# Rows of softmax maxima turned by a store and a load through memory instead of TensorE products

**Profile.** The page is one execution under the profiler, slowest core; times in us unless marked ns, Lnnn a source line. Parts: engine busy times, 40 slices in busy tenths (PEclk is TensorE's granted clock), DMA queues, the critical chain, the costliest instruction groups (busy, mean ns, idle before and its releaser), DMA issues. The chain is left out here.

```text
span 6650.2 us, 99378 instructions
## 1 busy us (share of the span) xinstructions
PE 6487.5 (98%) x34052; PEld 2958.5 (44%) x34052; DVE 5304.7 (80%) x6956; ACT 2848.5 (43%) x3697; POOL 3565.3 (54%) x1883
## 2 busy tenths in 40 slices
PE   7999999999999999999799999999999999999899
PEld 3444444434444434444344444444444444444344
DVE  6667766667766667766699999999999999998787
ACT  3344433344433344434544444444444444444111
POOL 2455444455444455444567667666666766766000
PEclk9999999999999999999899999999999999999999
DMA  4222122221122221122222222222222222222677
GB/s 119 75 66 55 42 64 75 75 66 53 44 64 75 75 66 51 47 64 66 62 85 79 73 86 80 71 86 81 79 77 85 79 73 86 80 71 78 152 186 174
DMA packets 433689, 526.31 MB, mean 79 GB/s; under 512 B 232752, under 2 KB 333616, under 8 KB 433264
## 3 DMA queue, kind: packets, MB, share of 16 engines
q1 hardware_dynamic: 433264, 520.36, 27.5%
HBM read 305.30 MB, written 147.29 MB: 68 GB/s over the span
## 5 line engine op out<-in xcount | busy, mean ns | idle before, releaser
L389 POOL TENSOR_TENSOR a_base<-a_base,a_probs 128x1024 f32<-128x1024 f32 x512 | 1220.8, 2417 | 664.3 <-PE a_ps L523 600.9
L1047 POOL TENSOR_TENSOR c_z<-c_z 128x1024 f32<-128x1024 f32 (+1 forms) x512 | 1095.3, 2139 | 845.5 <-DVE c_z L1322 825.3
L715 DVE TENSOR_REDUCE a_max<-a_ps 128x1 f32<-128x512 f32 x2048 | 1329.0, 685 | 171.1 <-PE a_ps L429 167.9
L1110 PE MATMUL c_y<-c_u_hi,c_toe 128*128 128x512 f16 x3584 | 1359.7, 379 | 7.0 <-DVE c_z L1322 4.7
L1111 PE MATMUL c_y<-c_u_lo,c_toe 128*128 128x512 f16 x3584 | 1359.5, 379 | 0.0
L1112 PE MATMUL c_y<-c_u_hi,c_toe 128*128 128x512 f16 x3584 | 1359.2, 379 | 0.0
L634 ACT ACTIVATE a_probs<-a_score 128x1024 f32<-128x1024 f32 x768 | 773.0, 1024 | 458.1 <-PE a_score L511 427.5
L1322 DVE TENSOR_TENSOR c_z<-c_y,c_cT 128x512 f32<-128x512 f32 x1024 | 678.7, 681 | 178.3 <-PE c_y L1112 174.0
L1201 ACT ACTIVATE c_u_hi<-c_u 128x1024 f16<-128x1024 f32 x512 | 539.9, 1055 | 600.6 <-DVE c_u L1296 591.2
L1314 DVE TENSOR_TENSOR c_u_lo<-c_u,c_u_hi 128x1024 f16<-128x1024 f32 x512 | 760.3, 1494 | 3.0 <-ACT c_u_hi L1201 3.0
L429 PE MATMUL a_ps<-a_ks,a_qs 96*128 96x512 f16 x2048 | 747.2, 382 | 2.7 <-issue 0.6
(11 more groups left out here) (152 smaller groups left out, 9579.2 us busy)
## 6 DMA issues: line engine op xcount, KB each, us to landing
c_toe<-toeplitz_halves SPq DMA_DIRECT2D x64, 704.0 KB, 5.5
a_xin<-in_x SPq DMA_DIRECT2D x64, 512.0 KB, 5.3
a_xres<-in_x SPq DMA_DIRECT2D x32, 1024.0 KB, 5.8
a_qs<-a_qk_hi SPq DMA_DIRECT2D x512, 64.0 KB, 2.0
x_rows<-a_xres SPq DMA_DIRECT2D x32, 1024.0 KB, 4.4
c_xr<-x_rows SPq DMA_DIRECT2D x64, 512.0 KB, 7.1
c_cT<-in_ctx_T SPq DMA_DIRECT2D x64, 512.0 KB, 3.7
c_cr<-in_ctx SPq DMA_DIRECT2D x64, 512.0 KB, 5.2
```

Source lines behind the costliest of these rows:

```text
L389: nc.gpsimd.tensor_tensor(base[:, g % 2, heads, :], base[:, g % 2, heads, :], block_of(g, t)[:, heads, :], ALU.add).then_inc(added, 1)
L715: nc.vector.reduce_max(maxima[:, g % 2, chunk, c:c + 1], bank[:, :], AX_X).then_inc(freed, 1)
L1047: nc.gpsimd.tensor_tensor(zz[:, :, 0:width], zz[:, :, 0:width], zz[:, :, width:2 * width], ALU.add).then_inc(tree_step, 1)
L1110: nc.tensor.matmul(out[:, :], w_hi, hi[:, cols], start=first, stop=False, skip_group_check=True)
```

**Timings so far.**

- time before, median of 3 runs: 6654.9 us (6651.34 to 6656.62)
- profiled execution: its own time, its span: 6652.04 us, 6650.2 us
- TensorE (PE) busy: 6487.5 us, 98%
- VectorE (DVE) busy: 5304.7 us, 80%
- ScalarE (ACT) busy: 2848.5 us, 43%
- GpSimd (POOL) busy: 3565.3 us, 54%
- DMA packets, bytes, share of 16 engines on the kernel's queue: 433264, 520.36 MB, 27.5%
- stretch from 700 to 3300 us (attention): PE, DVE, ACT, POOL busy: 2530.63, 1778.34, 1123.44, 1295.36 us

**Task.**

```python
q = x @ Wq.T
k = x @ Wk.T
v = x @ Wv.T
qh = q.reshape(b, s, N_QUERY, N_HEAD, D_HEAD)      # 16, 512, 4, 8, 32
kh = k.reshape(b, s, N_HEAD, D_HEAD)
vh = v.reshape(b, s, N_HEAD, D_HEAD)
scores = jnp.einsum('bsqhd,bthd->bqhst', qh, kh) * scale
probs = jax.nn.softmax(scores, axis=-1)
a_dot = jnp.einsum('bqhst,bthd->bsqhd', probs, vh)
```

**Change tried.**

`max_rows` and `rows_out`'s use of a bank go, so a batch takes eight banks fewer from the rotation. VectorE scales the maxima as they stand (128 x 16, on all partitions) into `mrow`, now for group 0 after its copies of stage q6 and for group g + 1 at step 0 of group g (before: in v0, and at step 1). SyncE stores this tile elementwise, transposed, to a tensor in memory, `head_max`, of two slots of 16 x 128 half-precision numbers, waits for the store, and loads the slot as one row of 4 x 512 into `qs[96]`.

```diff
@@ -83,7 +83,7 @@
     mem_jobs = {qq: [("mem", qq, st) for st in range(NS)] for qq in range(3)}
     mixed = lambda a, b: [job for pair in zip(a, b) for job in pair]
     return {"q4": mixed(mem_jobs[0], max_jobs[0:4]), "q5": mixed(mem_jobs[1], max_jobs[4:8]), "q6": max_jobs[8:16],
-            "q7": mixed(mem_jobs[2], max_jobs[16:20]), "v0": max_jobs[20:22] + [("rows", 0)] + max_jobs[22:27],
+            "q7": mixed(mem_jobs[2], max_jobs[16:20]), "v0": max_jobs[20:27],
             "v1": max_jobs[27:32]}.get(stage, [])
 
 
@@ -95,13 +95,8 @@
             n += 1
             if job[0] == "mem":
                 at[f"am{job[1]}"] = n
-            elif job[0] == "rows":
-                at["rows", 0] = n
     for g in range(NG):
         for t in range(NS):
-            if t == 1 and g + 1 < NG:
-                n += 1
-                at["rows", g + 1] = n
             n += 4 * (g + 2 < NG)
             n += g == NG - 1
             at["am3"] = n
@@ -121,7 +116,7 @@
 CHUNKS = [4, 0, 1, 2, 3, 5]
 
 
-def attention_phase(nc, x, W_T, memory, memory_norm, memory_weight, k, ident, ident_in, k_pad, toeplitz, toe_done, x1, nb):
+def attention_phase(nc, x, W_T, memory, memory_norm, memory_weight, k, ident, ident_in, k_pad, toeplitz, toe_done, head_max, x1, nb):
 
     with ExitStack() as ctx:
         def sb(name, shape, dt=F32):
@@ -152,7 +147,7 @@
         mem = sb("a_mem", [P, 2, DKV + 1])
         ones = sb("a_ones", [P, DH])
         maxima = sb("a_max", [P, 2, 4, NS])
-        mrow = sb("a_mrow", [16, 2, P], F16)
+        mrow = sb("a_mrow", [P, 2, 4 * NS], F16)
         stats = sb("a_stats", [P, NS, 2, 6])
         mv = sb("a_mv", [P, NS, 2])
         veps = sb("a_veps", [P, NS])
@@ -184,6 +179,8 @@
         xn_lo_done = sem("a_xn_lo_done")
         xT_in = [sem(f"a_xT_in{i}") for i in range(2)]
         mem_in = sem("a_mem_in")
+        mrow_done = sem("a_mrow_done")
+        mrow_out = sem("a_mrow_out")
         k_in = sem("a_k_in")
         k_zero = sem("a_k_zero")
         k_step = sem("a_k_step")
@@ -270,6 +267,17 @@
             for st in range(NS):
                 turn(0, first_halves(st), st)
 
+            def turn_maxima(n):
+
+                sp.wait_ge(mrow_done, n + 1)
+                sp.dma_start(head_max[n % 2].rearrange("n p -> p n"), mrow[:, n % 2, :], allow_slow_non_contiguous=True).then_inc(mrow_out, 16)
+
+            def fetch_maxima(b, g):
+
+                sp.wait_ge(mrow_out, 16 * (b * NG + g + 1))
+                rows = head_max[g % 2].rearrange("(a j s) p -> a j (s p)", a=1, s=NS)
+                sp.dma_start(qs[3 * DH:3 * DH + 1, 4 * g:4 * g + 4, :], rows).then_inc(ms_in[g % 2], 16)
+
             def half_of(rows, part):
 
                 return rows.rearrange("(t p) d -> p t d", p=P)[:, :, part * (D // 2):(part + 1) * (D // 2)]
@@ -316,11 +324,11 @@
                     if n == 2:
                         load_residual(b, 1, has_prev)
                 for g in range(NG):
+                    turn_maxima(b * NG + g)
                     if g == 7 and has_next:
                         sp.wait_ge(pr_filled, (b + 1) * 12)
                         turn(b + 1, halves_of[0], 0)
-                    sp.wait_ge(freed, b * FILLS + AT["rows", g])
-                    sp.dma_start(qs[3 * DH:3 * DH + 1, 4 * g:4 * g + 4, :], mrow[:, g % 2, :]).then_inc(ms_in[g % 2], 16)
+                    fetch_maxima(b, g)
                     if g == 7 and has_next:
                         for st in range(1, NS):
                             turn(b + 1, halves_of[st % 2], st)
@@ -414,7 +422,6 @@
 
             def batch(b, has_prev, has_next):
                 f = Count(b * FILLS)
-                scored = {}
                 for i in range(2):
                     pe.wait_ge(xT_in[i], 16 * NS * (b + 1))
 
@@ -428,7 +435,6 @@
                     bank = fill(f)
                     nc.tensor.matmul(bank[:, :], qs[0:3 * DH, 4 * g + chunk, c * P:(c + 1) * P], ks[0:3 * DH, (g % 2) * 4 + chunk, :],
                                      start=True, stop=True).then_inc(filled, 1)
-                    scored[g] = f.n
 
                 def mem_products(qq, st):
                     if st == 0:
@@ -439,13 +445,6 @@
                                              start=(c == 0), stop=(c == 1))
                     m.then_inc(filled, 1)
 
-                def max_rows(g):
-
-                    pe.wait_ge(freed, f.base + scored[g])
-                    bank = fill(f)
-                    nc.tensor.matmul(bank[0:16, 0:P], maxima[:, g % 2, :, :].rearrange("p j s -> p (j s)"), ident[:, :],
-                                     start=True, stop=True).then_inc(filled, 1)
-
                 def out_transposes(n, copied, f, step=1):
 
                     pe.wait_ge(freed, copied)
@@ -470,10 +469,8 @@
                 def side(job):
                     if job[0] == "max":
                         score_max(job[1] // 4, job[1] % 4, job[2])
-                    elif job[0] == "mem":
+                    else:
                         mem_products(job[1], job[2])
-                    else:
-                        max_rows(0)
 
                 for at, stage in enumerate(PROJ):
                     i = int(stage[1])
@@ -538,8 +535,6 @@
                     for t in range(NS):
                         more = g + 2 < NG
                         last = (g, t - 1) if t else (g - 1, 3)
-                        if t == 1 and g + 1 < NG:
-                            max_rows(g + 1)
                         if more:
                             score_max(g + 2, t, 0)
                         scores(g, t, 0)
@@ -633,8 +628,6 @@
                             act.wait_ge(s2_filled, b * 64 + 2 * (4 * g + t) + pair + 1)
                             nc.scalar.activation(block_of(g, t)[:, 2 * pair:2 * pair + 2, :], score[pair][:, :, :], ACT.Exp,
                                                  scale=DH ** -0.5 / (QK_S * QK_S)).then_inc(exp_done, 1)
-                        if t == 1 and g + 1 < NG:
-                            f.n += 1
                         if g + 2 < NG:
                             f.n += 4
                         if g == NG - 1:
@@ -703,6 +696,7 @@
             def batch(b, has_prev, has_next):
                 f = batch_fills = Count(b * FILLS)
                 his = Count(b * HIS)
+                scored = {}
 
                 def bank_ready(f=f):
                     n = f.next()
@@ -713,6 +707,7 @@
                     bank = bank_ready()
 
                     nc.vector.reduce_max(maxima[:, g % 2, chunk, c:c + 1], bank[:, :], AX_X).then_inc(freed, 1)
+                    scored[g] = f.n
 
                 def mem_mix(qq, st):
 
@@ -728,12 +723,13 @@
 
                 def rows_out(g):
 
-                    bank = bank_ready()
                     if g >= 2:
                         dve.wait_ge(ms_in[g % 2], 16 * (b * 4 + g // 2))
                     elif has_prev:
                         dve.wait_ge(ms_in[g % 2], 16 * (b * 4))
-                    nc.vector.tensor_scalar(mrow[:, g % 2, :], bank[0:16, 0:P], -1.0 / (QK_S * QK_S), None, ALU.mult).then_inc(freed, 1)
+                    dve.wait_ge(freed, f.base + scored[g])
+                    nc.vector.tensor_scalar(mrow[:, g % 2, :], maxima[:, g % 2, :, :].rearrange("p j s -> p (j s)"),
+                                            -1.0 / (QK_S * QK_S), None, ALU.mult).then_inc(mrow_done, 1)
 
                 def attn_mix(g, n, f, step=1):
 
@@ -754,12 +750,10 @@
                 def side(job):
                     if job[0] == "max":
                         maximum_of(job[1] // 4, job[1] % 4, job[2])
-                    elif job[0] == "mem":
+                    else:
                         if job in (("mem", 0, 0), ("mem", 2, 0)):
                             dve.wait_ge(xres_in[job[1] // 2], 16 * (b + 1))
                         mem_mix(job[1], job[2])
-                    else:
-                        rows_out(0)
 
                 for at, stage in enumerate(PROJ):
                     i = int(stage[1])
@@ -784,6 +778,8 @@
                         dve.wait_ge(pr_filled, b * 12 + 10 + i + 1)
                         nc.vector.tensor_scalar(v[:, 2 * i:2 * i + 2, :], score[i][:, 0, :].rearrange("p (s e) -> p s e", s=2),
                                                 1.0 / (XN_S * W_S), mixw[:, 4:5], ALU.mult, ALU.mult).then_inc(pr_freed, 1)
+                    if stage == "q6":
+                        rows_out(0)
                     if has_next:
                         for st in (BN_AT if has_prev else BN_FIRST).get(stage, ()):
                             bn(b + 1, st)
@@ -803,7 +799,7 @@
 
                 for g in range(NG):
                     for t in range(NS):
-                        if t == 1 and g + 1 < NG:
+                        if t == 0 and g + 1 < NG:
                             rows_out(g + 1)
                         if g + 2 < NG:
                             for c in range(4):
@@ -1652,6 +1648,7 @@
```

(3 more changed lines are left out.)

**After the run.** Slower: a run takes 11.7% more time than it did.

The changed kernel takes 7428.2 us (median of 4, 7418.41 to 7442.55) against 6654.1 us: ratio 1.1167, 95% interval 1.1152 to 1.1181. It is slower by 774 us; the forecast was 49 us.

The account below looks back on a forecast made before the run. The prediction took TensorE to bound the attention phase, where the change acts. It summed 6655 us - 31 us for removed slots + 80 us for stalls at group 0 to 6704 us, between 6650 and 6785.

Parts of the forecast that it names:

- TensorE bounds the phase, and the slots of the products that made the rows are gained: Attention phase: TensorE's matmuls run back to back; removing 112 slots of 0.28 us in groups gains 31 us.
- The store takes 6 to 8 us: Store to memory: 128 packets per DMA engine make 4 to 6 us, plus about 2 us to start and confirm.
- Group 0 of each batch is late, since SyncE comes to its store behind twelve copies: Group 0: only 4.4 us for store and load, 7.5 + 2.0 needed; about 5 us stall, 16 times, 80 us.
- Within the other groups store and load fit, 14 us for 9: Inside a group: maxima ready at about 3200, rows wanted at 3214.05; 14 us for perhaps 9, so no stall.
- A stall costs its length: Group 0 of each batch: TensorE's queue is in order, so the stall of about 5 us is lost, 80 us in all.
- The case for the other side: Store: small packets cost 10 ns or so, it lands in 2.5 us, no stall remains; 6624 us; faster given 0.12.
- the upper end: Store of 10 us, giving 120 us of stalls; much over that the groups would wait too; range ends at 6785 us.

**Why the prediction was wrong.**

**The main cause.** The elementwise store writes 2048 numbers of 2 bytes, neighbours in memory, and is confirmed 15.3 us after its issue (median of 128). Until then a transfer issued behind it is not reported as landed, whether the store is on the same queue (SyncE's) or on another (ScalarE's), and at times engines stop too. With the rows still made by TensorE and only this store added, read by nobody, the kernel took 7413.4 us against 6650.8; with the changed kernel's store made in 32-byte runs, which leaves the maxima in another order and all else as it is, it took 6633.3 us. So the store's form accounts for the whole loss and the rest of the change is a small gain.

**TensorE bounds the phase, and the slots of the products that made the rows are gained: right in kind.** 31 us were forecast. With the 32-byte store the kernel gained 17.5 us, while TensorE was busy 29 us less in the phase (3064.8 to 3035.5 us). The difference is given back in short waits: 22 us that are new (8.9 for VectorE's maxima, 6.8 for its copy of v, 6.5 for the loads) in place of 11 us of other ones before.

**The store takes 6 to 8 us: the step that failed.** It was sized from the work that a packet makes for a DMA engine, 36 ns for 1.4 KB. It should have been 15.3 us. The work is less than that, 8.4 ns, and the last packet is through 2.3 us after the issue (median); what takes time is the confirmation behind them, in the store looked at, 10 us in which the record shows no activity of the DMA engines. No row of the kernel before has a small store to memory, so this term stood on a row of another kind. That the confirmation depends on neighbours was shown by the same 2048 single elements: 3.9 us when each had 576 bytes to itself (kernel: 6716.9 us), 13.5 us when they lay 4 bytes apart in 64 bytes for each partition (7229.1 us). In both runs the load took four rows of another tensor. Half the elements, as neighbours, took 13.8 us (one run).

**Group 0 of each batch is late, since SyncE comes to its store behind twelve copies: right, and under-sized.** 5 us a batch were forecast. In the batch looked at TensorE waited 18.1 us, since the store took 15.0 us and the load behind it 6.4 us, not 2. The sixteen waits make 290 us.

**Within the other groups store and load fit, 14 us for 9: wrong.** 15.1 + 3.2 us do not fit, and 61 of the 112 groups stalled by more than 1 us, 4.5 us in the median, 279 us in sum. Together with group 0 the scores waited 496.1 + 74.5 = 571 us, nearly all of TensorE's 610 us of new idle time. With the store for group 0 issued ahead of the copies the kernel still took 7252.1 us (one run), the long stall having moved to group 1.

**A stall costs its length: wrong.** After 76 of the 77 stalls of over 1 us TensorE ran at the lower clock for a while; the granted clock in the phase fell from 1.00 to 0.90, and after a stall matmuls of 512 columns started every 0.43 us and not every 0.22. Its busy time was 215 us longer than with the 32-byte store, which has the same products. By the Trainium skill, "TensorE: Matmul & The Clock Gate", Part 1, a TensorE that has been idle runs at 1.2 GHz until it has been busy again, with 426.7 ns between matmuls of 512 columns against 215.7. The trace agrees, with 0.43 and 0.22 us.

**What was not in the sum: the store disturbs those who do not wait for it.** The case for the other side and the upper end were both argued on how long the store itself lasts. With the rows made by TensorE and the unread store on ScalarE's queue the kernel took 7635.2 us. There the packets of a row's transfer from SyncE's queue started within 1.3 us of its issue, but the scores that wait for it began 13.4 us after it (medians of 92 stalled groups) and 16.8 us after the store's issue: the packets were through, and the confirmation came with the store's. In the changed kernel VectorE, ScalarE and TensorE at times stop together and begin again when a store is confirmed. VectorE and ScalarE have 26 long waits of this kind, 102 us in sum, and none in the kernel before or with the 32-byte store. Here the load is issued at that moment, 16.4 us after the store of 487.91 ("remote": the profile names nothing on this core that ended the wait):

```profile
500.42 0.95 PE L454 MATMUL a_ps<-ident,a_sumT 128*128 128x4 f32 x8
504.27 0.24 SPq L279 DMA_DIRECT2D a_qs<-head_max  x1
504.33 1.29 DVE L709 TENSOR_REDUCE a_max<-a_ps 128x1 f32<-128x512 f32 x2 [4.77 <-remote]
504.38 1.02 ACT L629 ACTIVATE a_probs<-a_score 128x1024 f32<-128x1024 f32 x1 [4.68 <-remote]
```

Held-up instruction fetches would fit, as the profile has a DMA queue for instructions, but this is inferred: in the run with the store on ScalarE's queue engines stopped until 2052 us, and that queue shows no packet between 2022.8 and 2054.5 us. By the Trainium skill, "DMA: Bandwidth & Descriptors", Queues, rings and completion order, the increment that reports a transfer lands only after every earlier write of that DMA engine, across its queues. By that rule a transfer behind the store is reported no sooner than the store, on whichever queue. The run with ScalarE's queue agrees, with packets 1.3 us and scores 13.4 us after the issue.

**What stays open.** Why neighbouring 2-byte writes are slow to be confirmed, and where the distance begins that frees them: between 4 bytes (13.5 us) and 576 bytes (3.9 us) nothing was run. What exactly the stopped engines waited for is not shown either.

**What to carry to other kernels.**

Size a transfer to memory by when it is confirmed and by what stands behind it, not by the work of its packets: a 4 KB store that was confirmed in 1.4 us in runs of 32 bytes took 15.3 us in neighbouring elements of 2 bytes, and moving it to another queue did not free the others. Before a store is put into a loop, ask which other transfers must be reported as landed in that time, small ones with a deadline first. If TensorE has no slack, add the slow clock after each stall to its length: here 610 us more of idle time came with 215 us from the clock.

**What the hardware did that I had not expected.**

- A store nobody reads cost 763 us: a transfer of 4 KB within the chip's on-core memory, 1.7 us alone, took 18 us behind it. With the store on another queue the packets of such transfers started within 1.3 us and the scores waited for 13.4 us (medians).
- 2048 single stores of 2 bytes: 15.3 us as neighbours, 3.9 us at 576 bytes' distance. Half of them as neighbours: 13.8 us.
- A load of 2048 single elements 576 bytes apart onto one partition took 27 us (issue at 2134.83, first use at 2162.04) where four rows of 1 KB took 2.0 us (median of the 18 loads that TensorE waited for).
- VectorE's scaling of 128 x 16 numbers, median 0.17 us, took up to 1.85 us in the changed kernel; read from PSUM, 16 x 128, it was never over 0.27 us before. The cause is open.
